# An audio tower on one core: the inverses of the global attention's softmax sums by ScalarE, with re-laid slot tables

## Chip, cores and metric

One core of a Trainium2 chip runs the whole program in one launch. The metric is the device time in microseconds (us), a median over runs; a lower time is better. The engines are named as in the profile: PE is TensorE's matmul, PEld its weight load, DVE is VectorE, ACT is ScalarE, POOL is GpSimd, and SP is the engine that issues the DMAs.

## What is computed

The input is 32 batches of audio; each gives C = 626 rows of 128 features. Cut to what matters here, for each batch:

```python
h = mdct(x)                                   # windowed transform, 626 x 128
x1 = layernorm(h)
local = softmax_of_top5(Q1 K1' / sqrt(32)) V1 # 4 heads of 32, "local" attention
glob  = softmax(Q2 K2' / sqrt(32)) V2         # Q2, K2, V2 from local, "global" attention
h = h + layernorm(x1 + glob @ Wo2) * gamma + beta
n = layernorm(layernorm(h)) * ln_g + ln_b
a = n @ attn_w + layernorm(h)                 # "mix"
y = gelu(a @ fc1[e] + b1) @ fc2[e] + b2       # "up", "down": expert e belongs to the batch
out = h + gelu(y @ next_w + next_b)
```

## The kernel before

All is float32; scores are made from operands split into two parts. The 626 rows are five tiles of 128 (the last has 114). A softmax is made turned over: a tile of 128 keys by a chunk of queries. The 626 queries are three chunks of 256, 256 and 114 columns (`CHUNK`).

**A software pipeline of iterations.** Iteration `it` works on several batches at once. It has two phases, X and Y, of 40 slots each, and every engine walks through the same slots in order. Phase X makes the scores of the local attention of batch `it` (`S_AT[0]`) and the exponents and products of the global attention of batch `it - 2` (`T_AT[0]`, `V_AT[0]`); phase Y makes the scores of the global attention of batch `it - 1` (`S_AT[1]`) and the exponents and products of the local attention of batch `it` (`T_AT[1]`, `V_AT[1]`). A slot number of 40 or more falls into the next phase. What the program calls units (the transform `mdct`, transposes `turn` and `turn_n`, projections `q1`, `k1`, `v1`, `q2`, `k2`, `v2`, `wo2`, and `mix`, `up`, `down`, `next`, `rows1`, `rows2`) stand in the slot tables `UNITS`. These tables of constants set the order of the instructions on every engine; each engine executes its own in that order, and semaphores make it wait for the others.

**The flow of one attention.** PE makes a score tile into one of two PSUM buffers (L594, L595) and DVE takes its maximum or its eight largest (L830, L827); from those come limits that go back as DMAs into the operands. Then PE makes a turned score tile of two heads (L610, four heads in the third chunk) into one of the three banks of `ring`. ACT takes its exponent into `prob` (L739) and so frees the bank. For the local attention DVE then masks it (L877). PE multiplies `prob` with the values (L630) and with ones (L634), into the two halves of `product`: the weighted values, and the sums of the weights. When the five key tiles of a chunk are done, ACT copies both halves to `stage` (L749, `copy_out`, at the slots `O_AT`), DVE makes the reciprocals of the sums in pieces of 128 columns (L889, at `I_AT`, five in an attention) and multiplies (L894, at `D_AT`) into `attnT`, from which the projections read.

**The ring.** Every unit also writes a bank of `ring`, in the order in which PE comes to it; a bank is free again when ACT has copied it out, and after `q1`, `k1`, `q2`, `k2` only when DVE has also made the low part of the split from it (L917, `parts`). So PE can be at most three ring users ahead of ACT and of these DVE steps.

**The gelus.** At slot 0 of phase Y, ACT runs two gelus (L767 over 2504 columns, L770 over 640). Gelu and Exp lie in different function tables, so ACT loads a table ahead of the first and again ahead of the next exponent (`ACT_TABLE_LOAD`). PE's next ring users meanwhile wait for ACT once the three banks are full.

**POOL** makes the layernorms from statistics of DVE (L906): after `wo2` the sum `hh` (L1013), its norm, `h`, the second norm, and `nrm` (L987), which PE turns over as `turn_n` (L659).

Of the kernel before, what the change touches and what calls it, by code (L numbers as in the profile page):

```python
# [13 lines left out]
P = 128  # L14
# [53 lines left out]
class Plan:  # L68
# [15 lines left out]
            0: [("v2", -2, 1), ("rows2", -2, 0)],  # L84
            3: [("next", -4, 1)],
            9: [("turn_n", -3, 0)],
            11: [("mix", -3, 0)],
            13: [("turn_n", -3, 1)],
            14: [("up", -3, 0)],
            15: [("v1", 0, 0), ("q2", -1, 0), ("rows2", -2, 1)],  # L90
            18: [("up", -3, 1)],
            20: [("k2", -1, 0), ("mix", -3, 1)],
            21: [("q2", -1, 1), ("up", -3, 2)],
            22: [("up", -3, 3), ("k2", -1, 1)],
            27: [("up", -3, 4)],
            30: [("up", -3, 5)],
            33: [("up", -3, 6)],
            34: [("v1", 0, 1)],
            37: [("up", -3, 7)],
            38: [("rows1", 0, 0)],  # L100
        },
        Y: {
            6: [("mdct", 2, 0)],
            9: [("turn", 1, 0)],
            10: [("turn", 1, 1)],
            14: [("q1", 1, 0)],
            15: [("wo2", -2, 0)],
            16: [("wo2", -2, 1)],
            20: [("q1", 1, 1)],
            21: [("mdct", 2, 1)],  # L110
            22: [("k1", 1, 0)],
            23: [("k1", 1, 1)],
            26: [("down", -3, 0), ("v2", -1, 0)],
            31: [("down", -3, 1)],
            36: [("rows1", 0, 1)],
            37: [("next", -3, 0)],
# [5 lines left out]
        (2, 6, 6, 8, 8, 11, 11, 14, 15, 20, 20, 21, 22, 22, 24, 29, 29, 32, 34, 39),  # L122
        (0, 1, 3, 5, 8, 8, 11, 11, 18, 18, 22, 22, 23, 24, 26, 27, 29, 34, 34, 40),
# [3 lines left out]
        (4, 4, 4, 6, 7, 8, 10, 10, 12, 16, 18, 20, 22, 24, 24, 26, 28, 29, 31, 32, 37, 37, 37, 38, 39),  # L127
        (3, 4, 10, 11, 11, 14, 15, 16, 18, 19, 19, 23, 24, 24, 26, 30, 32, 32, 34, 37, 42, 42, 42, 42, 44),
    )

    M_AT = (9, 13, 16, 23, 23, 23, 31, 36, 36, 38, 40, 40, 40, 48, 48)

    V_AT = (
        (15, 15, 21, 21, 21, 24, 34, 34, 34, 34, 39, 39, 39, 41, 42),
        (22, 25, 25, 32, 32, 34, 34, 40, 40, 42, 46, 46, 48, 51, 51),
# [3 lines left out]
        (22, 35, 42),  # L139
        (32, 43, 54),  # L140
    )

    I_AT = (
        (25, 33, 34, 34, 46),
        (32, 45, 49, 51, 52),
    )

    D_AT = (
        (33, 35, 48),
        (47, 51, 58),  # L150
# [4 lines left out]
            12: [("limits2", -2, 1)],  # L155
            30: [("limits1", 0, 0)],
            39: [("limits1", 0, 1)],
# [3 lines left out]
            20: [("stats_hh", -2, 0)],  # L161
            29: [("limits2", -1, 0)],
            31: [("stats_h2", -2, 0)],
            37: [("stats_h", 2, 0)],
        },
    }

# [93 lines left out]
def build(nc, xT, mats, cols, rows_in, experts, out):  # L261
# [6 lines left out]
    with ExitStack() as ctx:  # L268
# [89 lines left out]
        inverse_found = sem("inverse_found")  # L358
# [371 lines left out]
        def _(act):  # L730
# [12 lines left out]
            def copy_out(it, back, phase, chunk):  # L743
                n_c = CHUNK[chunk][1]
                act.wait_ge(block_done, block_number(it, phase, NT * (chunk + 1), back))
                before = plan.user_before(it, back, phase, chunk, 3, STAGES)
                if before:
                    act.wait_ge(divided, before)
                act.copy(stage[:, plan.place_in(phase, chunk, 3, STAGES), :, 0:n_c], product[:, :, 0:n_c]).then_inc(product_free, 1)  # L749
# [13 lines left out]
            def job(it, name, off):  # L763
                if name == "gelus":
# [3 lines left out]
                    if plan.has(it, off - 1):  # L768
                        act.wait_ge(z_biased, batch(it, off - 1, 1, 1))
                        act.activation(gz[:], gz[:], ACT.Gelu).then_inc(gz_ready, 1)  # L770

            def body(it):
                if it.index == -1:
                    act.wait_ge(prep_v, 15)
                for phase in (X, Y):
                    for slot in range(SLOTS):
                        for name, off, _ in plan.JOBS[phase].get(slot, []):
                            job(it, name, off)
                        for back, q, s in plan.t_phase(it, phase, slot):
                            for chunk in range(3):  # L780
                                if plan.O_AT[q][chunk] == s:
                                    copy_out(it, back, q, chunk)
                            for i in range(TURNED):
# [5 lines left out]
            act.wait_ge(prep_v, 5)  # L789
            iterations(body)  # L790

        @block.vector
        def _(dve):
# [85 lines left out]
            def divide(it, back, phase, chunk, s):  # L879
# [3 lines left out]
                here = stage[:, plan.place_in(phase, chunk, 3, STAGES), :, :]  # L883
                pieces = ((0, P), (P, P)) if n_c > P else ((0, n_c),)
                first = 2 * chunk
                for n, (at, size) in enumerate(pieces):
                    if plan.I_AT[phase][first + n] == s:
                        dve.wait_ge(product_free, chunk_number(it, phase, chunk + 1, back))
                        dve.reciprocal(here[:, 1, at:at + size], here[:, 1, at:at + size]).then_inc(inverse_found, 1)  # L889
                if plan.D_AT[phase][chunk] == s:  # L890
                    dve.wait_ge(inverse_found, it.at(lambda j: 5 * plan.t_before(j - back, phase) + first + len(pieces)))
                    if chunk == 0 and (it.index + off >= 1):
                        computed(dve, it, off - 1, ("v2", "wo2")[a], 1)
                    dve.tensor_tensor(attnT[a][:, lo_c:lo_c + n_c], here[:, 0, 0:n_c], here[:, 1, 0:n_c], ALU.mult).then_inc(divided, 1)  # L894
# [217 lines left out]
```

## Time and profile before

| | |
|---|---|
| median of 3 runs | 2711.98 us (2710.95 to 2712.45) |
| the profiled execution: its time, its span | 2709.97 us, 2708.2 us |
| busy share: PE, PEld, DVE, ACT, POOL | 94%, 71%, 78%, 60%, 44% |
| the chain that ended last, by engine | PE 71%, DVE 13%, ACT 6%, issue 4%, POOL 4% |
| mean granted TensorE clock | 0.973; full from about 200 us to 2500 us |
| DVE reciprocals (L889) | 320, 290.8 us busy |

A busy share is that of the whole span; records of PE overlap, so that a busy PE is not PE at its peak. For PE this document therefore looks at the distance from one start to the next within the timeline. The clock stood at full speed (1.00, which is 2.4 GHz) in all the middle of the run, and below only while the pipeline fills and drains.

### The profile page before, as it was taken

The numbers are of one execution on the slowest core, as the hardware profiler recorded it, in microseconds if no ns is written. First come the engines' busy times: TensorE is split into PE (matmuls) and PEld (weight loads), VectorE is DVE, ScalarE is ACT, GpSimd is POOL, SyncE is SP. The second block draws the span as 40 slices with busy tenths as digits, with TensorE's granted clock in tenths as the row PEclk, the third lists the DMA queues.
The fourth block names the chain that finished last, engine by engine and source line by source line (L and its number), as shares of the span: only waits on it lengthen the run. The fifth ranks groups of instructions, "written<-read, shape, count | busy, mean of one in ns | idle before, by whom it ended". The sixth has DMA issues, their size and how long they took to land.

```text
span 2708.2 us, 68538 instructions
## 1 busy us (share of the span) xinstructions
PE 2534.9 (94%) x26322; PEld 1909.3 (71%) x26322; DVE 2106.2 (78%) x3794; ACT 1621.3 (60%) x3134; POOL 1186.5 (44%) x2059
## 2 busy tenths in 40 slices
PE   5799999999999999999999999999999999999985
PEld 4466777777777777777777777777777777777663
DVE  3688888888888888888888888888888888887630
ACT  1355666665666665666666566666656666765643
POOL 3114443455543445554344555434455534444433
PEclk6899999999999999999999999999999999999987
DMA  3323343333334334333323423432342343333121
GB/s 85 73 72 76 78 102 85 78 93 93 82 83 102 77 76 103 85 82 91 94 76 86 102 75 83 99 93 74 88 102 74 83 102 86 77 93 76 41 53 32
DMA packets 111154, 223.90 MB, mean 83 GB/s; under 512 B 18832, under 2 KB 38864, under 8 KB 110800
## 3 DMA queue, kind: packets, MB, share of 16 engines
q1 hardware_dynamic: 110832, 219.53, 33.0%
q8 instruction: 212, 3.47, 0.5%
q14 instruction: 110, 0.90, 0.1%
HBM read 49.22 MB, written 31.23 MB: 30 GB/s over the span
## 4 chain that ended last, share of the span: by engine, by line
PE 71%; DVE 13%; ACT 6%; issue 4%; POOL 4%; SPq 1%; DMA 1%; POOLq 0%; DVEq 0%; ACTq 0%
PE ring L610 15%; PE product L630 12%; PE product L634 10%; PE scores L594 6%; PE ring L697 5%; DVE prob L877 5%; PE ring L701 5%; PE scores L595 5%; DVE most L830 4%; PE ring L672 3%; PE ring L680 3%; POOL hh L1013 2%; DVE stat L906 1%; DVE parts L917 1%; PE ring L690 1%
## 5 line engine op out<-in xcount | busy, mean ns | idle before, releaser
L739 ACT ACTIVATE prob<-ring 128x512 f32<-128x512 f32 (+3 forms) x1600 | 868.8, 590 | 415.9 <-PE ring L610 373.2
L827 DVE MAX8 top<-scores 128x8 f32<-128x626 f32 (+1 forms) x640 | 495.1, 803 | 196.2 <-PE scores L595 191.1
L830 DVE TENSOR_REDUCE most<-scores 128x1 f32<-128x626 f32 (+1 forms) x640 | 490.1, 799 | 125.3 <-PE scores L595 120.4
L630 PE MATMUL product<-prob,val 128*32 128x256 f32 (+1 forms) x7680 | 528.3, 347 | 2.9 <-DVE prob L877 2.4
L634 PE MATMUL product<-prob,ones 128*32 128x256 f32 (+1 forms) x7680 | 516.1, 340 | 0.0
L877 DVE SCALAR_TENSOR_TENSOR prob<-prob 128x1024 f32<-128x1024 f32 (+3 forms) x480 | 476.8, 1026 | 19.1 <-ACT prob L739 19.1
L1049 POOL TENSOR_TENSOR gz<-gz,h_old 128x640 f32<-128x640 f32 x32 | 49.3, 1541 | 851.4 <-ACT gz L770 851.4
L889 DVE RECIPROCAL stage<-stage 128x128 f32<-128x128 f32 (+1 forms) x320 | 290.8, 918 | 120.3 <-ACT stage L749 120.2
L634 PEld LDWEIGHTS product<-prob,ones 128*32 128x32 f32 (+1 forms) x7680 | 239.6, 110 | 110.7 <-issue 0.9
L630 PEld LDWEIGHTS product<-prob,val 128*32 128x32 f32 (+1 forms) x7680 | 195.6, 109 | 154.4 <-issue 24.1
L749 ACT COPY stage<-product 128x512 f32<-128x512 f32 (+1 forms) x192 | 97.3, 507 | 262.9 <-PE product L634 262.9
L610 PE MATMUL ring<-stack1a 104*128 104x256 f32 (+3 forms) x960 | 167.7, 298 | 32.1 <-DVE parts L917 20.1
L610 PE MATMUL ring<-stack1b 104*128 104x256 f32 (+3 forms) x960 | 165.4, 295 | 26.3 <-DVE parts L917 22.5
L610 PE MATMUL ring<-stack2b 104*128 104x256 f32 (+3 forms) x960 | 180.7, 301 | 4.2 <-DMA stack2b<-limit_row 3.6
L697 PE MATMUL ring<-xaT,expert 128*128 128x242 f32 (+1 forms) x512 | 182.5, 439 | 1.0 <-ACT xaT L761 0.8
L610 PE MATMUL ring<-stack2a 104*128 104x256 f32 (+3 forms) x960 | 179.0, 298 | 0.4
L1013 POOL TENSOR_TENSOR hh<-xf,hxp 128x640 f32<-128x640 f32 x32 | 49.6, 1549 | 294.0 <-ACT xf L454 294.0
L610 PEld LDWEIGHTS ring<-stack1a 104*128 104x128 f32 (+1 forms) x960 | 135.6, 191 | 50.7 <-issue 25.6
L610 PEld LDWEIGHTS ring<-stack2b 104*128 104x128 f32 (+1 forms) x960 | 139.0, 190 | 37.6 <-issue 16.2
L610 PEld LDWEIGHTS ring<-stack1b 104*128 104x128 f32 (+1 forms) x960 | 134.7, 190 | 41.9 <-issue 20.8
L610 PEld LDWEIGHTS ring<-stack2a 104*128 104x128 f32 (+1 forms) x960 | 137.9, 189 | 34.2 <-issue 16.7
L701 PE MATMUL ring<-gT,expert 128*128 128x242 f32 (+1 forms) x512 | 151.2, 440 | 3.0 <-ACT gT L767 3.0
(140 smaller groups left out, 5025.9 us busy)
## 6 DMA issues: line engine op xcount, KB each, us to landing
stack1a<-parts SPq DMA_DIRECT2D x192, 156.5 KB, 3.7
stack1b<-parts SPq DMA_DIRECT2D x192, 156.5 KB, 3.7
stack2a<-parts SPq DMA_DIRECT2D x192, 156.5 KB, 3.7
stack2b<-parts SPq DMA_DIRECT2D x192, 156.5 KB, 3.6
spill<-hx SPq DMA_DIRECT2D x32, 640.0 KB, 5.9
hxp<-spill SPq DMA_DIRECT2D x32, 640.0 KB, 4.7
expert<-experts SPq DMA_DIRECT2D x32, 514.5 KB, 3.5
h_old<-h SPq DMA_DIRECT2D x32, 320.0 KB, 3.6
```

Source lines behind the costliest of these rows:

```text
L594: pe.matmul(scores[0:m, k % 2, S0:S1], q, kk[:, 0:N0], start=True, stop=True)
L595: pe.matmul(scores[0:m, k % 2, S1:S0 + C], q, kk[:, N0:C], start=True, stop=True).then_inc(scores_full, 1)
L610: mm = pe.matmul(ring[0:m, at, x * n_c:(x + 1) * n_c], both[:, 1, h, j * P:j * P + m], both[:, 0, h, lo_c:lo_c + n_c], start=True, stop=True)
L630: pe.matmul(product[h * DK:(h + 1) * DK, 0, 0:n_c], val[a][0:m, j, h * DK:(h + 1) * DK], weights[:, h, :], start=(j == 0), stop=False)
L634: mm = pe.matmul(product[h * DK:(h + 1) * DK, 1, 0:n_c], ones[0:m, :], weights[:, h, :], start=False, stop=(j == NT - 1))
L697: mm = pe.matmul(o[:, 0:n_c], expert[:, k * P:(k + 1) * P], xaT[:, lo_c:lo_c + n_c], start=True, stop=True)
L701: mm = pe.matmul(o[:, 0:n_c], expert[:, HID + k * D:HID + (k + 1) * D], gT[:, k, lo_c:lo_c + n_c], start=(k == 0), stop=(k == KH - 1))
L739: act.activation(prob[0:m, plan.place_in(phase, b, BLOCKS, RING), heads[0]:heads[-1] + 1, 0:n_c], ring[0:m, n % BANKS, 0:len(heads) * n_c] ...
L827: dve.max(top[0:m, k, :], src).then_inc(scores_free, 1)
L830: dve.tensor_reduce(most[0:m, k:k + 1], src, AX.X, ALU.max, negate=True).then_inc(scores_free, 1)
L877: dve.scalar_tensor_tensor(here, here, KEPT, here, ALU.is_ge, ALU.mult).then_inc(masked, 1)
L889: dve.reciprocal(here[:, 1, at:at + size], here[:, 1, at:at + size]).then_inc(inverse_found, 1)
```

## The change

For the global attention (phase X of the tables, index 0) ACT no longer copies both halves of `product` with one instruction. It copies the weighted values, and takes the natural logarithm of the sums straight from PSUM into `stage`; later, at the new slots `N_AT`, it overwrites the logarithm with Exp(-1.0 * x), which is the inverse of the sum. DVE's five reciprocals of that attention are gone; its multiplication stays, and waits for ACT's `inverse_found`. The local attention keeps DVE's reciprocals. The table that has both Exp and Ln is loaded by hand after the gelus of every iteration and once at the start. And nearly every number of the slot tables is another.

```diff
+                here = stage[:, plan.place_in(phase, chunk, 3, STAGES), :, 0:n_c]
+                if phase == 1:
+                    act.copy(here, product[:, :, 0:n_c]).then_inc(product_free, 1)
+                else:
+                    act.copy(here[:, 0, :], product[:, 0, 0:n_c])
+                    act.activation(here[:, 1, :], product[:, 1, 0:n_c], ACT.Ln).then_inc(product_free, 1)
+
+            def inverse(it, back, chunk):
+
+                here = stage[:, plan.place_in(0, chunk, 3, STAGES), 1, 0:CHUNK[chunk][1]]
+                act.wait_ge(product_free, chunk_number(it, 0, chunk + 1, back))
+                act.activation(here, here, ACT.Exp, scale=-1.0).then_inc(inverse_found, 1)
...
+                    act.preload_act_table_set("natural_log_exp_and_others")
...
-    O_AT = (
-        (22, 35, 42),
+    O_AT = (
+        (25, 37, 44),
...
+    N_AT = (27, 39, 46)
...
+                if a == 0:
+                    dve.wait_ge(pieces_found, batch(it, off, 5, (2, 4, 5)[chunk]))
+                else:
+                    dve.wait_ge(inverse_found, batch(it, off, 3, chunk + 1))
```

**ACT around the gelus, before.** The names: `prob<-ring` is an exponent that frees a ring bank, `gT<-gT` and `gz<-gz` are the gelus, `stage<-product` is the copy out, `hraw` the transform's copy, `x1T` that of `turn`, `parts` the high part of a split.

```order
L441 COPY limit_row<-ring 8x512
L739 ACTIVATE prob<-ring 114x4x114
L767 ACT_TABLE_LOAD
L767 ACTIVATE gT<-gT 128x2504
L770 ACTIVATE gz<-gz 128x640
L749 COPY stage<-product 128x2x114
L739 ACT_TABLE_LOAD
L739 ACTIVATE prob<-ring 128x512 x2
L431 COPY hraw<-ring 128x512
L435 COPY x1T<-ring 128x512
```

**The same place after.** L750 is the logarithm, L756 the Exp that ends the inverse, L735 the exponent, L774 and L777 the gelus.

```order
L749 COPY stage<-product 128x256
L750 ACTIVATE stage<-product 128x256
L437 COPY limit_row<-ring 8x512
L768 ACTIVATE gT<-ring,expert 128x242
L756 ACTIVATE stage<-stage 128x256
L735 ACTIVATE prob<-ring 128x4x114
L735 ACTIVATE prob<-ring 114x4x114
L774 ACT_TABLE_LOAD
L774 ACTIVATE gT<-gT 128x2504
L777 ACTIVATE gz<-gz 128x640
L778 ACT_TABLE_LOAD
L427 COPY hraw<-ring 128x512
```

There are two table loads in an iteration as before; a logarithm and an inverse of the second chunk now stand ahead of the first one, and the copy of the third chunk moved behind the second.

**PE where it needs the banks of `q1` back, before.** `x1T,mat 128x384` and `128x242` are the two halves of q1, `mat,attnT` is `wo2`, `stack1a` a turned tile of the local attention.

```order
L672 MATMUL ring<-x1T,mat 128x384
L610 MATMUL ring<-stack1a 128x256 x2
L684 MATMUL ring<-mat,attnT 128x128 x4
L610 MATMUL ring<-stack1a 128x256 x2
L684 MATMUL ring<-mat,attnT 114x128
```

**After** (L668 is q1 and then k1, L697 is `down`, L590 and L591 a score tile, L606 a turned tile).

```order
L668 MATMUL ring<-x1T,mat 128x384
L668 MATMUL ring<-x1T,mat 128x242
L697 MATMUL ring<-gT,expert 128x384 x4
L590 MATMUL scores<-stack2b 128x314
L591 MATMUL scores<-stack2b 128x312
L606 MATMUL ring<-stack1a 114x256 x2
L668 MATMUL ring<-x1T,mat 128x384
L697 MATMUL ring<-gT,expert 128x242 x4
```

Before, the third ring user behind q1's first half is a turned tile that comes right after `wo2`; now it is a turned tile that comes after q1's second half and the long first half of `down`.

**DVE between the statistics of `hh` and the low parts of q1 and k1, before** (L917 are the low parts, q1's with `fcol`, k1's with `col`; L877 are the masks, L830 maxima, L906 statistics).

```order
L906 BN_STATS stat<-hh 128x6 x5
L917 SCALAR_TENSOR_TENSOR parts<-ring,fcol,parts 128x242
L830 TENSOR_REDUCE most<-scores 128x1 x2
L917 SCALAR_TENSOR_TENSOR parts<-ring,col,parts 128x384
L830 TENSOR_REDUCE most<-scores 128x1
L877 SCALAR_TENSOR_TENSOR prob<-prob 128x1024
L877 SCALAR_TENSOR_TENSOR prob<-prob 114x1024
L877 SCALAR_TENSOR_TENSOR prob<-prob 128x1024
L917 SCALAR_TENSOR_TENSOR parts<-ring,col,parts 128x242
```

**After** (L934 are the low parts, L889 the masks, L842 maxima, L923 statistics).

```order
L923 BN_STATS stat<-hh 128x6 x5
L889 SCALAR_TENSOR_TENSOR prob<-prob 128x1024
L842 TENSOR_REDUCE most<-scores 128x1
L934 SCALAR_TENSOR_TENSOR parts<-ring,fcol,parts 128x384
L934 SCALAR_TENSOR_TENSOR parts<-ring,fcol,parts 128x242
L889 SCALAR_TENSOR_TENSOR prob<-prob 128x1024
L842 TENSOR_REDUCE most<-scores 128x1
L889 SCALAR_TENSOR_TENSOR prob<-prob 128x1024
L934 SCALAR_TENSOR_TENSOR parts<-ring,col,parts 128x384
L842 TENSOR_REDUCE most<-scores 128x1 x3
L934 SCALAR_TENSOR_TENSOR parts<-ring,col,parts 128x242
```

All four low parts now stand behind the statistics of `hh`; before, q1's first stood ahead of them, and three masks in a row stood ahead of k1's last.

## Rows read from the trace of the kernel before

**Rows 1.** Windows view, core 0, 300 us: busy us of PE, PEld, DVE, ACT, POOL; clock, DMA

```profile
1200.00:1500.00 300.00, 290.66 (x3105) 221.21 (x3102) 250.17 (x448) 194.31 (x375) 135.20 (x233) 1.00 0.34 84
```

**Rows 2.** Chain that ended last: start us, us, engine, line; one iteration later than rows 3

```profile
1317.17 1.28 ACT L767
```

**Rows 3.** ACT timeline at the gelus: start us, us, engine, line, operation, operands, count

```profile
1237.78 1.28 ACT L767 ACT_TABLE_LOAD   x1
1239.07 2.30 ACT L767 ACTIVATE gT<-gT 128x2504 f32<-128x2504 f32 x1
1241.27 0.72 ACT L770 ACTIVATE gz<-gz 128x640 f32<-128x640 f32 x1
...
1242.24 1.28 ACT L739 ACT_TABLE_LOAD   x1
1243.54 1.08 ACT L739 ACTIVATE prob<-ring 128x512 f32<-128x512 f32 x2
```

**Rows 4.** PE timeline of the same iteration, places where it waited or could wait

```profile
1241.39 1.95 PE L650 MATMUL ring<-mat,xt 128*128 128x128 f32 x16
...
1243.61 0.31 PE L595 MATMUL scores<-stack2a 96*128 96x312 f32 x1
1244.19 0.66 PE L655 MATMUL ring<-ident,x 128*128 128x128 f32 x4 [0.27 <-ACT prob L739]
...
1247.98 1.15 PE L684 MATMUL ring<-mat,attnT 128*128 128x128 f32 x8
1249.76 0.48 PE L610 MATMUL ring<-stack1b 104*128 104x256 f32 x2 [0.63 <-ACT xf L454]
...
1251.96 0.68 PE L672 MATMUL ring<-x1T,mat 128*128 128x242 f32 x2 [0.23 <-ACT prob L739]
...
1260.72 0.48 PE L610 MATMUL ring<-stack1b 104*128 104x256 f32 x2 [1.07 <-DVE parts L917]
...
1284.82 0.66 PE L659 MATMUL ring<-ident,nrm 128*128 128x128 f32 x4
```

**Rows 5.** Waits of PE between 600 and 2100 us: us in total, times, longest

```profile
PE ring L610 <- DVE parts L917: 24.8, 25, 1.1
```

**Rows 6.** DVE timeline: low part of q1's first half, three masks, k1's last part

```profile
1249.00 0.61 DVE L917 SCALAR_TENSOR_TENSOR parts<-ring,fcol,parts 128x384 fp32r<-128x384 f32 x1
...
1256.71 3.49 DVE L877 SCALAR_TENSOR_TENSOR prob<-prob 128x1024 f32<-128x1024 f32 x3
1260.11 0.47 DVE L917 SCALAR_TENSOR_TENSOR parts<-ring,col,parts 128x242 fp32r<-128x242 f32 x1
```

**Rows 7.** PE timeline at the end of a run of products

```profile
1268.42 0.62 PE L630 MATMUL product<-prob,val 114*32 114x256 f32 x8
1268.85 0.61 PE L634 MATMUL product<-prob,ones 114*32 114x256 f32 x8
1269.40 0.40 PE L594 MATMUL scores<-stack2a 96*114 96x314 f32 x1
1269.63 0.30 PE L595 MATMUL scores<-stack2a 96*114 96x312 f32 x1
1269.77 0.30 PE L594 MATMUL scores<-stack2a 96*114 96x314 f32 x1
```

**Rows 8.** Page, groups of instructions: count, busy us, mean ns, idle before

```profile
L889 DVE RECIPROCAL stage<-stage 128x128 f32<-128x128 f32 (+1 forms) x320 | 290.8, 918 | 120.3 <-ACT stage L749 120.2
```

**Rows 9.** Source view of L749: duration ns min/median/max, first and last start, forms

```profile
L749 ACT COPY stage<-product x192: 327/586/588, 88.0 to 2648.1; 128x512 f32<-128x512 f32 x128, 128x228 f32<-128x228 f32 x64
```

**Rows 10.** POOL timeline: the first step after the statistics of `h`, and `nrm`

```profile
1267.98 1.01 POOL L964 TENSOR_TENSOR part<-stat 128x5 f32<-128x5 f32 x1 [1.59 <-DVE stat L906]
...
1280.43 1.77 POOL L987 TENSOR_SCALAR nrm<-xf,rstd_x 128x128 f32<-128x128 f32 x5 [0.21 <-POOL xf L987]
```

**Rows 11.** SP timeline: the issue of the twelve transfers of a stack

```profile
1260.67 8.12 SPq L508 DMA_DIRECT2D stack1a<-parts  x12
```

**Rows 12.** Page, DMA issues: operands, count, KB each, median us from issue to landing

```profile
stack1a<-parts SPq DMA_DIRECT2D x192, 156.5 KB, 3.7
```

More of the change, by code:

```diff
@@ L154 @@
         X: {
-            12: [("limits2", -2, 1)],
-            30: [("limits1", 0, 0)],
-            39: [("limits1", 0, 1)],
+            9: [("limits2", -2, 1)],
+            34: [("limits1", 0, 0)],
+            36: [("limits1", 0, 1)],
         },
@@ L748, in copy_out @@
                     act.wait_ge(divided, before)
-                act.copy(stage[:, plan.place_in(phase, chunk, 3, STAGES), :, 0:n_c], product[:, :, 0:n_c]).then_inc(product_free, 1)
+                here = stage[:, plan.place_in(phase, chunk, 3, STAGES), :, 0:n_c]
[8 more added lines that the diff above has]
+                act.activation(here, here, ACT.Exp, scale=-1.0).then_inc(inverse_found, 1)
             def unit(it, u):
@@ L782, in body @@
                                     copy_out(it, back, q, chunk)
+                                if q == 0 and plan.N_AT[chunk] == s:
+                                    inverse(it, back, chunk)
                             for i in range(TURNED):
@@ L877, in mask, with invert, divide @@
                 dve.scalar_tensor_tensor(here, here, KEPT, here, ALU.is_ge, ALU.mult).then_inc(masked, 1)
-            def divide(it, back, phase, chunk, s):
+            def invert(it, back, chunk, s):
+                n_c = CHUNK[chunk][1]
+                here = stage[:, plan.place_in(1, chunk, 3, STAGES), 1, :]
+                for n, (at, size) in enumerate(((0, P), (P, P)) if n_c > P else ((0, n_c),)):
+                    if plan.I_AT[2 * chunk + n] == s:
+                        dve.wait_ge(product_free, chunk_number(it, 1, chunk + 1, back))
+                        dve.reciprocal(here[:, at:at + size], here[:, at:at + size]).then_inc(pieces_found, 1)
+            def divide(it, back, phase, chunk):
                 a, off = plan.T_ATTN[phase], plan.T_OFF[phase] - back
                 lo_c, n_c = CHUNK[chunk]
[L883 to L894, printed above, removed]
+                here = stage[:, plan.place_in(phase, chunk, 3, STAGES), :, 0:n_c]
+                if a == 0:
+                    dve.wait_ge(pieces_found, batch(it, off, 5, (2, 4, 5)[chunk]))
+                else:
+                    dve.wait_ge(inverse_found, batch(it, off, 3, chunk + 1))
+                if chunk == 0 and (it.index + off >= 1):
+                    computed(dve, it, off - 1, ("v2", "wo2")[a], 1)
+                dve.tensor_tensor(attnT[a][:, lo_c:lo_c + n_c], here[:, 0, :], here[:, 1, :], ALU.mult).then_inc(divided, 1)
             def job(it, name, off, part):
@@ L935, in body @@
                             for chunk in range(3):
-                                divide(it, back, q, chunk, s)
+                                if q == 1:
+                                    invert(it, back, chunk, s)
+                                if plan.D_AT[q][chunk] == s:
+                                    divide(it, back, q, chunk)
                         for u in plan.slot_units(it, phase, slot):
```

91 lines of the change are left out of this document (43 added, 48 removed).

## The prediction

> **What bounds the kernel now.** I read the windows first, then the chain, then PE's timeline with its waits, and from there the engines that PE waits for. In a window from the middle of the run PE is busy 290.66 us of 300 at the full clock, DVE 250.17 and ACT 194.31 [rows 1]. So PE is nearly full, DVE has a sixth of its time free, ACT a third. The pipeline is periodic: the same table load stands at 1237.78 and at 1317.17 [rows 2, 3], so an iteration takes 79.39 us, and 32 batches make 2540 of the span's 2708 us; the rest fills and drains the pipeline. A gain has to come out of PE's part of those 79.4 us, that is from waits of PE or from pieces of PE's own work that depend on its order.
>
> PE's waits show as gaps between one start and the next. Within one iteration two kinds matter [rows 4]. The first comes from ACT, around the gelus. From the first table load to the next exponent pass 5.76 us [rows 3]; meanwhile PE has only three banks to fill, and the transposes start 0.58 us after a record that is normally followed after 0.15, a loss of 0.43. Behind the gelus ACT has a backlog, of which the 0.23 at 1251.96 is one wait; with its smaller neighbours I count 0.7. The second kind comes from DVE. The turned tile at 1249.76 takes the bank of q1's first half, whose low part DVE writes from 1249.00 to 1249.61 [rows 6]; the profile names a copy of xf beside it, but that copy frees another bank. `wo2` ahead of it needs 0.86 us (8 records at the 0.107 of the transform's 16 in 1.7) and takes 1.78, so 0.92 is lost. The tile at 1260.72 waits 1.07 (1.22 from start to start) for k1's last low part, which stands behind three masks of 3.49 us together. The waits view has 25 of this kind between 600 and 2100 us [rows 5]. In sum PE loses 1.15 us to ACT and 2.14 to DVE in an iteration; all other stretches run without gaps that matter.
>
> **The change, part by part.**
>
> *Removed.* Half of the 320 reciprocals, 145 us of DVE in the run, 4.5 us in an iteration [rows 8]. Hardly any of it lies on PE's path: the reciprocals of the global attention stand in phase X and at the gelus, where DVE has time, and the two waits on DVE come some 10 us later, in phase Y. The direct saving I take as 0 (bounds 0 and 0.9 us in an iteration, the one reciprocal nearest ahead of that stretch).
>
> *Added.* A copy of 512 columns takes 586 ns and one of 228 takes 327 [rows 9], so 0.91 ns for a column, and 0.35 us for an instruction of 256 columns, 0.23 for 114. An iteration loses two long copies and a short one (1.50 us), and gets for each of the first two chunks a copy, a logarithm and an Exp (2 x 1.05) and for the third 0.69: 2.79 us, so ACT works 1.3 us longer, 41 us in the run. The trace has no logarithm: its cost lies between nothing more than the copy's and, if it took the 0.54 us of an exponent of 512 columns [rows 3], 0.2 us more each, 0.6 in an iteration. I take the copy's, whose shape is nearest. In phase X the work of PE covers it, since ACT is 65% busy [rows 1]; one copy, logarithm and Exp (1.05 us) stand right ahead of the gelus and delay them.
>
> *The table loads.* The order has two in an iteration, as before, so nothing is added in the steady state. In the fill and the drain there are nine more in all (71 against 62), of 1.28 us [rows 3], 11.5 us of an ACT that mostly waits there: 0, bounds 0 and 11.5. The Trainium skill, "ScalarE: Activation LUTs", What ACT_TABLE_LOAD costs, adds a drain of 1.38 us to each load, 2.66 us in all. The trace doesn't agree: the gelu starts 1.29 us after the load does [rows 3]. By the page the bound would be 24 us.
>
> *The gelus, by the new order.* I set 0 at PE's end of the last product run of phase X. ACT then has a copy, a logarithm, a limit row, a gelu input, an Exp and two exponents, 3.2 us with 0.05 to 0.1 of overlap each, so that the table load starts at about 2.9. It comes back after 5.43 (the 5.76 less the short copy that no longer stands inside) and its first copy frees a bank 0.59 later, at 8.9. PE has until its fourth ring user 1.7 us of limits, `up` and turned tiles, seven score tiles of 0.29 (two records of 0.145 [rows 7]), the transform (1.7), two turned tiles (0.6), five product blocks of 114 columns (1.9, by their columns from the 0.86 of 256 [rows 7]) and the edges of two runs (0.5): 8.5. It waits 0.4, as before. Then PE is paced by ACT, at 0.54 an exponent [rows 3], through five ring users with about 0.2 each, 1.0 where it was 0.7. Waits on ACT: from 1.15 to 1.4, **+0.25**.
>
> *The low parts, by the new order.* q1's two halves now stand together, and `down`'s first half (2.56 us of PE, 384 columns in eight passes) covers DVE behind them. By my walk through both engines the last `wo2` copy is out 13.5 us after 0; `hh` on POOL, statistics, a mask (1.16 [rows 6]) and a maximum bring DVE to q1's low parts at 17.8, done at 18.4, and PE wants the bank at 18.5: no wait, though the margin is 0.1. k1's first low part stands behind two masks and two maxima and costs 0.4, and the score tile behind it another 0.45, because its buffer waits for the same DVE. k1's last part comes in time. Waits on DVE: from 2.14 to 0.85, **-1.29**.
>
> *PE's own order.* A run of products costs at its end: the next record starts 0.55 instead of 0.43 after the last, and the first score record takes 0.23 instead of 0.14 [rows 7], 0.2 us a run. The order has 14 runs in an iteration where it had 15: **-0.2**. Other neighbours show no such cost.
>
> *What is moved closer to its inputs.* `turn_n` comes 15 slots after the statistics of `h` where it came 18 after them. POOL needs 14.2 us from its first step at 1267.98 to the end of `nrm` at 1282.20 [rows 10], and PE came at 1284.82 [rows 4], 2.6 to spare. By the walk 0.8 is left: I put **+0.25** (0 to 2.3). The limits of the third local chunk queue on SP behind twelve transfers of 8.12 us [rows 11]; landing 3.7 after issue [rows 12] they come 0 to 0.8 us too late: **+0.15**.
>
> The sum is 0.25 - 1.29 - 0.2 + 0.25 + 0.15 = -0.84 us in an iteration. Some 30 of the 32 iterations are full: -25 us. Fill and drain I leave, plus or minus 10. The profiled span of 2708.2 becomes 2683; the execution's time was 1.8 above its span, and the median 2.0 above that time, so 2687.
>
> **The rivals.**
>
> *No change: the waits on DVE form again.* The queue behind the statistics of `hh` is as long as before, and the margin at q1 is 0.1. If DVE comes 0.8 later there, both waits are back and the rest cancels: 2712. For it speaks that DVE has no wait of its own from the statistics to k1; against it the 2.56 us of cover.
>
> *Slower: POOL's norm sets `turn_n`.* If DVE and not PE paces the stretch from the statistics of `h` to `turn_n`, the DVE and PE work between them is only 12.1 us, POOL's 14.2 is longer, and PE waits 2 us where I put 0.25. It decides once DVE's statistics come more than 0.8 us after my walk. Price: (-0.84 - 0.25 + 2.0) x 30 = +27, so 2739. Against it speaks that by the walk DVE there waits 2.7 us for exponents, so PE is behind it.
>
> *Much faster: DVE was the bound.* If PE had room, all 145 us could come out: 2567. The rows speak against it: in the run of products PE starts every 256 columns 0.43 us apart with no wait at the full clock [rows 7], so its 290.66 of 300 is real work there. The rule behind this is in the Trainium skill, "Perfetto Trace Analysis", Identifying the Most-Contended Engine: judge PE's headroom by the weight loads' busy share and not by the matmuls'. By it PE would have 26% free (221.21 of 300 [rows 1]), and DVE with 83% would be the most contended engine. In these products the loads are short and the streaming sets the pace, so the trace doesn't bear it out.
>
> **How the numbers follow.** Forecast 0.60, no change 0.14, POOL 0.21, DVE the bound 0.05. A measurement here tells 0.2% (5.4 us) from nothing. The forecast's own range runs from 2658 (no adverse terms, the direct saving of half a reciprocal, a shorter drain) to 2707 (logarithms at the upper bound, margin lost at q1 alone). Faster by over 0.2%: nearly all of the forecast and the last case, 0.65; within: 0.14; slower: 0.21. For 8 in 10 the range leaves out the last case and the upper half of POOL's: 2655 to 2730.
>
> **What would show it.** Right: an iteration near 78.5 us in the chain; the wait at the k1 tile below 0.5 us and none behind `wo2` with DVE as its cause; no table load beside the gelus'; a logarithm of 256 columns near 0.35 us; and no wait of the turn_n transposes for `nrm`. Wrong: PE waiting at `turn_n` in every iteration, or DVE's low parts again over 1 us late, or an ACT backlog that reaches past q1.

## The result, and the profile after

The changed kernel takes 2894.95 us (2892.15 to 2897.72), 1.0677 times the time before (95% interval 1.0659 to 1.0696). It is 183 us slower where I forecast 25 us faster, and outside my range. Times are medians; of the four executions of the run stack2_first below one took 10264.92 us, the others 2819.63 to 2826.20.

The page of the changed kernel, part 4, the chain that ended last:

```profile
PE 48%; DVE 16%; SPq 16%; DMA 12%; issue 5%; POOL 2%; ACT 1%; POOLq 0%; DVEq 0%; ACTq 0%
SPq L504 14%; PE ring L606 10%; PE product L626 9%; PE product L630 7%; PE scores L590 5%; DVE most L842 5%; DVE prob L889 4%; PE scores L591 4%; PE ring L646 3%; DMA stack2b<-parts 3%; DMA stack2a<-parts 3%; DMA stack1b<-limit_row 3%; DMA stack1a<-limit_row 2%; DVE parts L934 2%; DVE top L839 2%
```

SP's queue and the transfers have 28% of the chain; before they had 2%. L504 is the loop that sends the twelve transfers of an operand stack: `stack1` holds the operands of the local attention's scores, `stack2` those of the global one, each in two buffers, a and b, that take turns. The limits (`limit_row`) follow into the same buffers by a transfer of their own. The waits of PE between 600 and 2100 us (us, times, longest) say the same. The wait for DVE's low parts [rows 5] is gone from the head of the list, and transfers have taken its place:

```profile
PE ring L606 <- DMA stack1b<-limit_row: 27.4, 9, 3.9
PE ring L606 <- DMA stack1a<-limit_row: 24.7, 8, 3.8
PE scores L590 <- DMA stack2b<-parts: 14.9, 8, 2.3
PE scores L590 <- DMA stack2a<-parts: 14.3, 9, 2.4
```

PE's timeline of the changed kernel shows both places, and what comes behind them:

```profile
1321.61 1.38 PE L606 MATMUL ring<-stack2b 104*128 104x114 f32 x8
1324.90 0.63 PE L590 MATMUL scores<-stack2a 96*128 96x314 f32 x1 [1.92 <-DMA stack2a<-parts]
1325.33 0.46 PE L591 MATMUL scores<-stack2a 96*128 96x312 f32 x1
...
1326.11 3.00 PE L646 MATMUL ring<-mat,xt 128*128 128x128 f32 x16
...
1361.14 0.40 PE L606 MATMUL ring<-stack1b 104*114 104x256 f32 x2
1364.38 1.10 PE L606 MATMUL ring<-stack1b 104*128 104x114 f32 x8 [2.84 <-DMA stack1b<-limit_row]
...
1366.72 1.10 PE L626 MATMUL product<-prob,val 128*32 128x256 f32 x8
1367.57 1.10 PE L630 MATMUL product<-prob,ones 128*32 128x256 f32 x8
```

The first global score tile waits 1.92 us for its operands, the local third chunk 2.84 us for its limits. Behind each wait PE runs slower: the same 16 records of the transform last 3.00 us where they lasted 1.95 [rows 4], and groups of eight product records start 0.85 us apart where it was 0.43 [rows 7]. The windows view of that iteration (PE, PEld, DVE, ACT, POOL busy, clock, DMA share, GB/s) has the clock for these stretches:

```profile
1310.12:1324.90 14.78, 12.83 (x128) 10.14 (x118) 9.04 (x29) 9.16 (x20) 0.00 (x0) 1.00 0.90 219
1324.90:1329.25 4.35, 4.35 (x22) 4.35 (x23) 1.52 (x2) 4.32 (x4) 1.10 (x1) 0.61 0.02 4
1329.25:1358.00 28.75, 28.32 (x291) 22.11 (x289) 26.02 (x41) 16.87 (x37) 12.70 (x20) 1.00 0.31 75
1358.00:1370.40 12.40, 9.56 (x108) 5.95 (x106) 6.90 (x13) 3.76 (x8) 10.41 (x25) 0.86 0.52 114
1370.40:1396.60 26.20, 26.00 (x290) 19.08 (x293) 20.61 (x29) 17.84 (x38) 10.96 (x20) 1.00 0.05 6
```

Behind the first wait the mean granted clock is 0.61, near the lower of its two levels (1.2 of 2.4 GHz); the stretch with the second wait has 0.86, the three others 1.00. The five stretches together are one iteration of 86.48 us, with PE busy for 81.05. The same window of the kernel before:

```profile
1237.78:1317.17 79.39, 77.07 (x833) 58.54 (x826) 65.68 (x119) 50.71 (x98) 37.19 (x64) 1.00 0.36 87
```

So this iteration is 7.1 us longer: PE idles 3.1 us more (5.43 against 2.32) and is 4.0 us longer busy. Most of that is the lower clock: at full speed the two slow stretches would have been shorter by up to 0.39 x 4.35 + 0.14 x 12.40 = 3.4 us, an estimate. Where no transfer is waited for, PE has hardly a gap: 28.32 us of 28.75, 26.00 of 26.20.

Why the operands come late stands on SP (timeline of the changed kernel):

```profile
1307.62 0.70 SPq L512 DMA_DIRECT2D stack2b<-limit_row  x1
1308.51 0.33 SPq L523 DMA_DIRECT2D hxp<-spill  x1
1308.96 0.36 SPq L526 DMA_DIRECT2D spill<-hx  x1
1310.12 9.74 SPq L504 DMA_DIRECT2D stack2a<-parts  x12
...
1350.25 9.24 SPq L504 DMA_DIRECT2D stack1a<-parts  x12
1359.61 0.72 SPq L512 DMA_DIRECT2D stack1b<-limit_row  x1
```

SP handles its program in order. Ahead of the two spill transfers of 640 KB (`spill<-hx` stores `hx` of one batch, `hxp<-spill` loads that of an earlier one back) it waits for the second part of `rows2`, which the new tables put at slot 24 of phase X instead of 15; so the spills now go out at 1308.5, right ahead of the global stack at 1310.12. Before, they went out 11 us ahead of it (SP timeline of the kernel before):

```profile
1293.79 0.33 SPq L527 DMA_DIRECT2D hxp<-spill  x1
1294.23 0.36 SPq L530 DMA_DIRECT2D spill<-hx  x1
1304.97 8.85 SPq L508 DMA_DIRECT2D stack2b<-parts  x12
```

And the local limits stand behind the local stack's twelve transfers. They are ready when ACT has copied `rows1` (ACT timeline of the changed kernel):

```profile
1354.67 0.23 ACT L437 COPY limit_row<-ring 8x114 f32<-8x114 f32 x1
```

That is at 1354.90, but they are issued at 1359.61, when the stack is through. The issues of the changed kernel, and under them those of the kernel before (KB each, median us from issue to landing):

```profile
stack2a<-parts SPq DMA_DIRECT2D x192, 156.5 KB, 5.4
...
stack2a<-parts SPq DMA_DIRECT2D x192, 156.5 KB, 3.7
```

The DMA engines are 90% busy from the issue of the changed kernel's global stack to the end of PE's wait for it.

### The profile page after: what moved, and what is told of

Read it like the earlier page. It is cut to its first block, busy times and chain, and to the rows that moved or that the text cites. A ratio compares the mean times of both kernels' runs of the same rounds, so it can differ in the third digit from the quotient of the medians.

```text
span 2892.6 us, 68519 instructions
## 1 busy us (share of the span) xinstructions
PE 2636.2 (91%) x26322; PEld 1997.1 (69%) x26322; DVE 2010.7 (70%) x3634; ACT 1672.4 (58%) x3335; POOL 1134.5 (39%) x2059
## 4 chain that ended last, share of the span: by engine, by line
PE 48%; DVE 16%; SPq 16%; DMA 12%; issue 5%; POOL 2%; ACT 1%; POOLq 0%; DVEq 0%; ACTq 0%
SPq L504 14%; PE ring L606 10%; PE product L626 9%; PE product L630 7%; PE scores L590 5%; DVE most L842 5%; DVE prob L889 4%; PE scores L591 4%; PE ring L646 3%; DMA stack2b<-parts 3%; DMA stack2a<-parts 3%; DMA stack1b<-limit_row 3%; DMA stack1a<-limit_row 2%; DVE parts L934 2%; DVE top L839 2%
## 5 line engine op out<-in xcount | busy, mean ns | idle before, releaser
L735 ACT ACTIVATE prob<-ring 128x512 f32<-128x512 f32 (+3 forms) x1600 | 876.8, 589 | 522.2 <-PE ring L606 434.7
L842 DVE TENSOR_REDUCE most<-scores 128x1 f32<-128x626 f32 (+1 forms) x640 | 500.6, 803 | 240.9 <-PE scores L591 240.2
L889 DVE SCALAR_TENSOR_TENSOR prob<-prob 128x1024 f32<-128x1024 f32 (+3 forms) x480 | 516.7, 1078 | 211.8 <-ACT prob L735 211.7
L626 PE MATMUL product<-prob,val 128*32 128x256 f32 (+1 forms) x7680 | 557.7, 364 | 1.7 <-ACT stage L747 1.0
L630 PE MATMUL product<-prob,ones 128*32 128x256 f32 (+1 forms) x7680 | 541.6, 355 | 0.0
L626 PEld LDWEIGHTS product<-prob,val 128*32 128x32 f32 (+1 forms) x7680 | 208.4, 114 | 140.2 <-issue 32.4
L606 PE MATMUL ring<-stack1a 104*128 104x256 f32 (+3 forms) x960 | 186.2, 303 | 45.8 <-DMA stack1a<-limit_row 40.1
L606 PE MATMUL ring<-stack1b 104*128 104x256 f32 (+3 forms) x960 | 182.4, 298 | 44.0 <-DMA stack1b<-limit_row 41.0
L606 PEld LDWEIGHTS ring<-stack1a 104*128 104x128 f32 (+1 forms) x960 | 148.8, 201 | 77.6 <-DMA stack1a<-limit_row 43.1
L606 PEld LDWEIGHTS ring<-stack1b 104*128 104x128 f32 (+1 forms) x960 | 145.9, 197 | 74.4 <-DMA stack1b<-limit_row 44.3
L606 PE MATMUL ring<-stack2b 104*128 104x256 f32 (+3 forms) x960 | 176.5, 298 | 3.9 <-DMA stack2b<-limit_row 3.0
L606 PE MATMUL ring<-stack2a 104*128 104x256 f32 (+3 forms) x960 | 176.2, 298 | 0.7 <-ACT prob L735 0.2
L984 POOL TENSOR_TENSOR part<-stat 128x5 f32<-128x5 f32 x96 | 72.3, 753 | 233.8 <-DVE stat L923 233.8
L606 PEld LDWEIGHTS ring<-stack2b 104*128 104x128 f32 (+1 forms) x960 | 139.8, 189 | 32.6 <-issue 9.8
L590 PE MATMUL scores<-stack2b 96*128 96x314 f32 (+1 forms) x320 | 126.9, 399 | 37.4 <-DMA stack2b<-parts 29.8
L606 PEld LDWEIGHTS ring<-stack2a 104*128 104x128 f32 (+1 forms) x960 | 140.3, 190 | 28.9 <-issue 9.6
L590 PE MATMUL scores<-stack2a 96*128 96x314 f32 (+1 forms) x320 | 124.4, 392 | 38.0 <-DMA stack2a<-parts 28.6
## 6 DMA issues: line engine op xcount, KB each, us to landing
stack1a<-parts SPq DMA_DIRECT2D x192, 156.5 KB, 4.5
stack1b<-parts SPq DMA_DIRECT2D x192, 156.5 KB, 4.4
stack2a<-parts SPq DMA_DIRECT2D x192, 156.5 KB, 5.4
stack2b<-parts SPq DMA_DIRECT2D x192, 156.5 KB, 5.4
```

The lines of the kernel that those rows point to most:

```text
L590: pe.matmul(scores[0:m, k % 2, S0:S1], q, kk[:, 0:N0], start=True, stop=True)
L606: mm = pe.matmul(ring[0:m, at, x * n_c:(x + 1) * n_c], both[:, 1, h, j * P:j * P + m], both[:, 0, h, lo_c:lo_c + n_c], start=True, stop=True)
L626: pe.matmul(product[h * DK:(h + 1) * DK, 0, 0:n_c], val[a][0:m, j, h * DK:(h + 1) * DK], weights[:, h, :], start=(j == 0), stop=False)
L630: mm = pe.matmul(product[h * DK:(h + 1) * DK, 1, 0:n_c], ones[0:m, :], weights[:, h, :], start=False, stop=(j == NT - 1))
L735: act.activation(prob[0:m, plan.place_in(phase, b, BLOCKS, RING), heads[0]:heads[-1] + 1, 0:n_c], ring[0:m, n % BANKS, 0:len(heads) * n_c] ...
L842: dve.tensor_reduce(most[0:m, k:k + 1], src, AX.X, ALU.max, negate=True).then_inc(scores_free, 1)
```

## The experiments

In the cuts of code, "..." stands for what is left out.

**The two halves of the change.** First the new arithmetic in the old tables; of its edit against the kernel before, the tables of the inverses:

```diff
-    I_AT = (
-        (25, 33, 34, 34, 46),
-        (32, 45, 49, 51, 52),
-    )
+    N_AT = (24, 35, 43)
+    I_AT = (32, 45, 49, 51, 52)
```

> The changed kernel's arithmetic (logarithm and Exp on ScalarE, no reciprocals for the global attention) in the slot tables of the kernel before; the inverses stand at slots 24, 35 and 43. Theory T (the transfers): the loss of 183 us is all in the new tables, which make TensorE wait for operands in flight, so this kernel gives 2690 to 2720 us, with no wait for a transfer in the steady state. Rival A (ScalarE): the logarithms and Exps, 1.3 us more in an iteration, or their cost beside the gelus make the loss; then this kernel is near 2895 us, at least 2800.

Measured: 2726.62 us, 1.0049 (1.0034 to 1.0064), 15 us more than the 2711.68 beside it and a little above what I expected; PE waited for a transfer only four times in 1500 us. Then the new tables with the old arithmetic; of its edit against the changed kernel, the same tables:

```diff
-    N_AT = (27, 39, 46)
-    I_AT = (35, 39, 47, 50, 54)
+    I_AT = (
+        (27, 27, 39, 39, 46),
+        (35, 39, 47, 50, 54),
+    )
```

> The new slot tables with the arithmetic of before (one copy of both halves on ScalarE, reciprocals on VectorE at the slots where the changed kernel has ScalarE's inverses). Theory T: 2880 to 2910 us, with the same two waits, on the second stack and on the local limits, some 170 us of TensorE's idle in sum, and a granted clock near 0.94. Rival A: near 2712 us.

Measured: 2864.27 us, 1.0565 (1.0549 to 1.0580), somewhat below what I expected, with the same two waits. PE also waits 30.4 us in 1500 for DVE's maxima and eight largest, of which more below. The tables alone make 153 of the 183 us, the arithmetic alone 15; the two together lose more than their sum.

**The stack ahead of the spills.** In the changed kernel, on SP:

```diff
+                if plan.has(it, -1):
+                    send_stack(it, 1, -1)
                 ...
                     sp.dma_start(spill[it.index + 1], ...)
-                if plan.has(it, -1):
-                    send_stack(it, 1, -1)
```

> The changed kernel with one thing moved: SyncE issues the twelve transfers of the global attention's operands ahead of the two spill transfers of 640 KB instead of right behind them. Theory T with collision: the landing of these twelve falls from 5.4 back to about 3.7 us, issue gets shorter too, the wait of the first global score tile falls from about 2 us to under 0.3, and the clock no longer drops behind it (1.9 us), so about 4 us in an iteration: 2770 to 2800 us. Rival B (the transfers are late because q2 and k2 come late and twelve issues take 9 us, collision or not): the landing stays over 5 us, and the time over 2870 us.

Measured: 2825.92 us, 69 us less than the changed kernel; no wait for that stack is left among PE's longest. The issues:

```profile
stack2a<-parts SPq DMA_DIRECT2D x192, 156.5 KB, 3.8
```

The collision is confirmed, with less gain than I priced. To see that the table entry causes it, I put that one entry back:

```diff
-            15: [("up", -3, 0), ("q2", -1, 0)],
+            15: [("up", -3, 0), ("q2", -1, 0), ("rows2", -2, 1)],
-            24: [("rows2", -2, 1)],
```

> The changed kernel with one entry of its tables put back: the unit rows2, second part, stands at slot 15 of phase X as before, not at 24. SyncE waits for this unit ahead of the two spills and of the global operands' transfers. Theory T with collision: with the unit early the spills go out well ahead, the landing of the twelve falls back to 3.7 us, and the time to that of stack2_first, 2815 to 2840 us. Rival: the spills wait for something else that the new tables put late, and the time stays over 2870 us.

Measured: 2827.32 us, landing 3.7 us, the same as by the other way. One number of one unit is worth 68 us.

**The limits past the stack.** In the changed kernel ACT sends the second part of the local limits, right behind its copy:

```diff
-                    send_limits(it, 0, 1, 0)
+                    if name == "rows1" and part == 1:
+                        act.wait_ge(ring_free, number + 1)
+                        act.dma_start(stack[0][...], limit_row[...]).then_inc(limits_in[0][1], 16)
```

> The changed kernel with one thing moved: the second part of the local limits is sent by ScalarE's queue, right behind the copy that makes it, and no longer by SyncE behind twelve transfers of the local operands. Theory T: the wait of the third chunk's first tile (about 3 us) and the half-clock stretch behind it (2.6 us) vanish, 5 to 6 us in an iteration: 2720 to 2750 us. Rival B: the stretch is long enough that the next operand in line, the first local score tile's, takes the place of the wait: over 2830 us.

Measured: 2752.15 us, 143 us less than the changed kernel and just above what I named. That wait is gone, and those for the global stack stay (34.2 us in 1500). It is the larger of the two. Both moves together:

> The changed kernel with both moves at once: the twelve global operands' transfers ahead of the spills on SyncE, and the second part of the local limits sent by ScalarE. Theory T: the two waits are separate, so the gains add: 2894 - 69 - 143 = 2682 us, 2670 to 2700, with a granted clock near 0.97 and no wait for a transfer in the steady state; the new tables then beat the kernel before. Rival B: another transfer (the twelve local operands, whose landing is still 4.4 us) takes over: over 2720 us.

Measured: 2684.22 us, 0.9893 (0.9877 to 0.9909). The gains add (2894.95 - 69 - 143 = 2683), and this version beats the kernel before by 1.1%. The longest of its waits of PE between 600 and 2100 us:

```profile
PE ring L605 <- DVE parts L940: 2.9, 15, 0.2
PE ring L605 <- DMA stack1b<-limit_row: 2.7, 4, 1.1
PE scores L589 <- DVE most L848: 2.1, 13, 0.2
```

**A swap on SP that failed.** Instead of ACT, SP sends the local limits ahead of the local stack:

```diff
-                if plan.has(it, 1):
-                    send_stack(it, 0, 1)
                 if plan.has(it, 0):
                     send_limits(it, 0, 1, 0)
+                if plan.has(it, 1):
+                    send_stack(it, 0, 1)
```

> The changed kernel with the order of SyncE alone altered: the global operands' twelve transfers ahead of the spills, and the second part of the local limits ahead of the local operands' twelve transfers instead of behind them. Theory T: the limits land some 4 us earlier and the wait for them goes; in exchange the local operands start about 6 us later and land about when the first local score tile comes, which may wait 0 to 1.5 us: 2680 to 2740 us. If the order behind SyncE were not what makes the limits late, the time would stay at the 2826 us of stack2_first.

Measured: 2874.01 us, missed by far. The SP timeline of this run:

```profile
1335.63 0.55 SPq L544 DMA_DIRECT2D h_old<-h  x1
1341.03 0.72 SPq L512 DMA_DIRECT2D stack1b<-limit_row  x1
1341.86 7.69 SPq L504 DMA_DIRECT2D stack1a<-parts  x12
```

PE's wait for the local limits is nearly gone (3.1 us in 1500), but the stack, which in the changed kernel follows `h_old` at once, now stands behind SP's wait for the limits and starts some 6 us later. The first local score tile waits for it, up to 3.8 us (57 us in 1500). In SP's one order either of the two is late; with ACT's queue for the limits neither was.

**How much of it is the clock.** PE gets idle work in the two places, into buffers that are overwritten; the wait for the free buffer moves ahead of the wait for the operands:

```diff
+            def fill(to, times):
+                for _ in range(times):
+                    pe.matmul(to, mdct[0], mat[:, 10:13, :]..., start=True, stop=True)
+                        fill(scores[:, 0, 512:896], 2)      # ahead of the wait for the global stack
+                        fill(ring[:, n % BANKS, 0:384], 5)  # ahead of the wait for the local limits
```

> The changed kernel with idle work for TensorE in the two places where it waits for transfers: two matmuls of 384 float32 columns (1.3 us) into the free score buffer ahead of the first global score tile, and five (3.2 us) into the free ring bank ahead of the third local chunk. The waits for the transfers stay, the results are overwritten. In the changed kernel an iteration that I looked at took 7.1 us longer than before, of which 3.1 was idle time of TensorE and 4.0 longer busy time at a mean clock of 0.96. Theory K: the clock falls because TensorE stands idle at these places; kept busy it stays at 1.00 in the steady state and some 3 us in an iteration come back: 2770 to 2810 us. Rival: the fall has another cause, or the added matmuls cost as much as they save: 2880 us or more.

Measured: 2819.64 us, 75 us less than the changed kernel, just outside what I named. The transfers land as late as before (5.4 us), yet the clock stays up. The windows from 600 to 2100 us, of the changed kernel:

```profile
600.00:2100.00 1500.00, 1408.25 (x14256) 1071.34 (x14254) 1088.68 (x1966) 903.08 (x1810) 606.13 (x1095) 0.95 0.36 81
```

and of this one:

```profile
600.00:2100.00 1500.00, 1477.74 (x15082) 1112.33 (x15082) 1127.82 (x2039) 938.36 (x1878) 644.18 (x1155) 1.00 0.37 83
```

The two waits cost 211 us in all (2894.95 - 2684.22, from the changed kernel to both_moved). So some 75 of the 211 are the clock that idling costs, the other 136 the waits themselves. PE's 81.3 us of waits for transfers in 1500 come near the same: 34 waits of 2.4 us on average, two in an iteration, are 143 us in 30.

**What the logarithms are worth.** The new tables with reciprocals on DVE and both moves:

> The kernel tables_only (new tables, reciprocals on VectorE) with the same two moves. With the reciprocals back VectorE has 4.5 us more in an iteration and ScalarE 1.3 us less. If the logarithms pay once the transfers are out of the way, this is 10 us or more slower than both_moved; if they cost what they cost in the old tables (15 us) or more, it is 10 us or more faster, 2650 to 2672 us.

Measured: 2710.85 us, 0.9992 (0.9983 to 1.0002): 27 us slower than both_moved. With the transfers out of the way the arithmetic of the change pays 1% in the new tables. Here the reciprocals lie on PE's path (DVE's timeline of both_recip, then PE's):

```profile
1307.93 1.75 DVE L891 RECIPROCAL stage<-stage 128x128 f32<-128x128 f32 x2
1309.59 2.33 DVE L829 MAX8 top<-scores 128x8 f32<-128x626 f32 x3
...
1310.40 0.41 PE L589 MATMUL scores<-stack1a 96*128 96x314 f32 x1 [1.06 <-DVE top L829]
```

Two reciprocals of the global attention stand ahead of DVE's eight largest, and PE waits 1.06 us for its score buffer. It does so in nearly every iteration: 26.3 us in 1500 for the eight largest and the maxima, against 2.1 in both_moved.

While the transfers were in the way the logarithms seemed to cost 31 us (2894.95 against 2864.27). A quicker PE comes to the late operands earlier: it waits up to 2.4 us for the global stack where tables_only has 1.3. It idles no longer in sum (91.75 us of 1500 against 96.88), but its granted clock is 0.95 against 0.98. So the 31 us go with the clock; no run takes this apart further.

**The 15 us in the old tables.** The third chunk as before, the others with logarithms:

```diff
-                if phase == 1:
+                if phase == 1 or chunk == 2:
...
+                                if q == 0 and chunk == 2 and s == 46:
+                                    dve.reciprocal(last, last).then_inc(inverse_found, 1)
```

> The kernel arith_only (old tables) with the third chunk of the global attention done as before, one copy on ScalarE and a reciprocal on VectorE; only the first two chunks keep logarithm and Exp. Theory G (the gelus): arith_only lost 15 us because the third chunk's logarithm and Exp stand between the two table loads and the exponents that TensorE waits for there (6.19 us from load to exponent against 5.76, 0.43 us in each of 32 iterations = 14 us); then this kernel is at 2707 to 2714 us. Rival: the loss is spread over the ScalarE work of all chunks (2.79 us in an iteration, of which the third has 0.69): 2720 to 2724 us.

Measured: 2746.54 us, 1.0117 (1.0100 to 1.0134). This missed both theories. In arith_only the ACT timeline shows the lengthened stretch that I had read:

```profile
1241.28 1.28 ACT L778 ACT_TABLE_LOAD   x1
...
1245.51 1.28 ACT L782 ACT_TABLE_LOAD   x1
1246.81 0.25 ACT L753 COPY stage<-product 128x114 f32<-128x114 f32 x1
1246.96 0.27 ACT L754 ACTIVATE stage<-product 128x114 f32<-128x114 f32 x1
1247.26 0.30 ACT L760 ACTIVATE stage<-stage 128x114 f32<-128x114 f32 x1
1247.47 1.06 ACT L739 ACTIVATE prob<-ring 128x512 f32<-128x512 f32 x2
```

But the load by hand also stands ahead of the copy of the third chunk, which in the kernel before ran ahead of the load. In arith_two the reciprocal on DVE waits for that copy:

```profile
1257.72 0.87 DVE L962 RECIPROCAL stage<-stage 128x114 f32<-128x114 f32 x1 [1.29 <-ACT stage L751]
```

It waits 46.2 us in the run, in 31 of the 32 iterations, ahead of the masks and low parts that PE waits for. PE's waits between 600 and 2100 us show both sides. Those for ACT's exponents are 8.3 us before, 18.9 in arith_only and 17.4 in arith_two. Those for DVE, with that for the copy of `xf` at the same tile, are 33.0 before, 27.1 in arith_only and 40.5 in arith_two. So in arith_only ACT's part loses and DVE's part gains, 5 us net in 1500, or some 8 of the 15 us; arith_two loses on both, 17 us in 1500. What makes the rest, and why the waits for ACT stay in arith_two, isn't settled.

**The moves in the old tables.** The kernel before with both moves:

> The kernel before with the same two moves as both_moved. In its tables no such wait exists, so the moves have nothing to win: 2705 to 2722 us (ScalarE gets one DMA issue more in an iteration). If the moves were a gain of their own, it would fall to about 2685 us as both_moved did.

Measured: 2758.90 us, 1.0184 (1.0165 to 1.0202), a miss that shows the mechanism from its other side. Behind the stack the spills run into the first part of the local limits (SP timeline):

```profile
1258.22 0.44 SPq L530 DMA_DIRECT2D hxp<-spill  x1
1258.78 0.37 SPq L533 DMA_DIRECT2D spill<-hx  x1
1261.60 0.73 SPq L516 DMA_DIRECT2D stack1b<-limit_row  x1
```

PE waits 18 us for limits in 1500, which before never happened there; over the run that is some 30 of the 47 us. Its waits for DVE's low parts (with the copy of `xf`) also rise, from 33.0 to 37.5 us in 1500. The two moves weren't tried one by one in these tables. Together they are no gain of their own; they fit one set of tables.

**One more move.** both_moved, with the load of the next input (which waits for the transform's second part) behind the stores and the copy of h:

> The kernel both_moved with one more move on SyncE: the load of the next input, which waits for the transform's second part, stands behind the stores and the copy of h, so that these go out early and POOL's h finds its buffer kept (the local operands' landing is 4.4 us in both_moved, and POOL and VectorE wait for that copy). Theory T: landing 3.7 us, the remaining waits for limits (4.6 us in 1500) and for h go, 5 to 10 us in the run: 2672 to 2682 us. Rival: nothing of this is on TensorE's path, 2684 us as both_moved.

Measured: 2677.19 us, 0.9873 (0.9858 to 0.9888), the fastest of all; POOL's wait for the copy of h is gone (93.9 us in 1500 in both_moved), and the local stack's landing is 3.7 or 3.8 where it was 4.4 or 4.5.

## Why the prediction was wrong

**The step that failed** is the last term of the sum, "the limits of the third local chunk queue on SP behind twelve transfers", which I put at 0.15 us in an iteration with a bound of 0.8, together with what I did not price at all: the global stack. By the gains of the two moves they cost 143 and 69 us, some 4.8 and 2.3 us in each of 30 iterations. The waits themselves are 3.1 us on average for the limits and 1.7 for the global stack (52.1 us in 17 and 29.2 in 17 between 600 and 2100 us); the rest goes with the clock. So the path was seen for the limits and far too small, and for the stack it was not seen. Three things were missing. I took 3.7 us for a landing, a number measured with the spills well out of the way, and did not ask where the new tables put the spills; SP's order shows it, since a unit that SP waits for had moved nine slots. I took the same 3.7 for the limits and let them be 0 to 0.8 us late; issued at 1359.61, they would by it have been 1.8 us late for a PE that stood ready at 1361.54 (1364.38 - 2.84), and they were 2.84 late. So my walk to that place was off by 1 us or more, and the landing by another. And I gave a wait of PE the price of its length, where the clock adds to it.

**The waits on DVE**, -1.29 us: right in kind, and more than I had. The low parts (L917 before, L940 in both_moved) cost PE 2.9 us in 1500 in both_moved, where it was 24.8, or 33.0 with the waits that the profile puts down to the copy of `xf`. With 2.1 us for maxima 0.3 us in an iteration is left, where I had left 0.85.

**The gelus**, +0.25: ACT behaves as walked, PE does not. ACT comes back with its first copy 5.52 us after the table load starts (1323.87 to 1329.39 in the changed kernel), where I had 5.43. But in both_moved PE has no wait on ACT in 1500 us that the waits view lists, where before it had 8.3 us, so this term was a gain and not a loss.

**The logarithm** of 256 columns takes 0.39 us where I estimated 0.35, the Exp 0.40 (ACT timeline of the changed kernel):

```profile
1321.49 0.39 ACT L750 ACTIVATE stage<-product 128x256 f32<-128x256 f32 x1
...
1322.59 0.40 ACT L756 ACTIVATE stage<-stage 128x256 f32<-128x256 f32 x1
```

**The reciprocals as worth nothing directly**: wrong for the new tables. There they are worth 27 us, 0.9 us in an iteration, which is my upper bound. In phase X, where I had said that DVE has time, two of them stand on PE's path.

**POOL's norm**, +0.25 and the slower rival: it did not happen; PE waits for `nrm` only in the drain, as it did before. **DVE the bound** did not happen either, nor did the waits on DVE form again.

**The sum without the transfers** comes out, but by luck in its parts. In both_moved the first table load of an iteration comes 78.42 us after the one before (ACT timeline):

```profile
1300.57 1.28 ACT L780 ACT_TABLE_LOAD   x1
...
1378.99 1.28 ACT L780 ACT_TABLE_LOAD   x1
```

I had 79.39 - 0.84 = 78.55 for the change; its 2684 us stand beside the 2687 forecast. That is the time of a kernel with the transfers mended, not of the one that was changed. And I had put the 25 us down to the order alone. By the runs the order with its transfers mended is worth nothing (both_recip, 0.9992), the arithmetic in the old order costs 15 us, and only the two together win 27. Nor do the terms fit one by one (the same iteration of both_moved):

```profile
1300.57:1378.99 78.42, 77.71 (x825) 59.31 (x825) 61.57 (x114) 51.69 (x105) 35.51 (x64) 1.00 0.38 90
```

PE idles 0.71 us where it idled 2.32 in the iteration shown of the kernel before, 1.6 less; my four terms of waits gave 0.64 less. Its busy time, which I had falling by 0.2, rises by 0.6.

## What to carry to other kernels

When a slot table moves a unit, follow it through every queue that waits for it: here one entry for a small unit held back two large transfers until they met the ones on which the next phase hangs. Take a landing time only together with what else is in flight, and price a wait of TensorE with the slower stretch behind it. And judge an edit of arithmetic with the other waits removed: the same logarithms looked 31 us bad and were 27 us good in one order, and cost 15 us in another.

## What the runs showed of the hardware

In this kernel the waits of TensorE cost about half as much again by its clock, 75 us on 136. After a wait of 1.92 us the granted clock was 0.61 over 4.35 us; after one of 2.84 us it was 0.86 over the 12.40 us that hold the wait, and groups of product records started 0.85 us apart instead of 0.43. Matmuls into free buffers, which compute nothing that is used, won the 75 us back. A stack's transfers of 156.5 KB landed 5.4 us after issue behind 1.28 MB of spills and 3.7 without them, and the twelve issues took 9.74 us there, where the two stacks shown of the kernel before took 8.12 and 8.85.
